# Gathering for expert choice: all low-rank rows split ahead of the loop, and probabilities picked by the fp32r selection matrix itself

## What was changed

The probabilities are kept as two fp32r parts in place of three bf16 parts, so that VectorE splits them in two operations in place of five. The bf16 copy `selb` of the selection matrix is gone; the fp32r matrix itself is the weights of the products with the probabilities, which have four columns each (two parts of the two experts) in place of 24, and VectorE adds the parts with one reduction for either half of the rows in place of four. The upper and lower parts of the low-rank rows are made for all half pairs without waiting for the gathering, in a buffer that is not used until later (`taps`). The loops over the pairs are written out.

```diff
--- before.py
+++ after.py
@@ -53,7 +53,7 @@
             pass_on = make_holder(nc, to_layer_2, side="right")
             keep["iota64"] = pass_on.sb("iota64", [P, CAP])
             keep["t_all"] = pass_on.sb("t_all", [P, NP, TILES * R])
-            keep["pr_all"] = pass_on.sb("pr_all", [P, NP, TILES, 3, E], BF16)
+            keep["pr_all"] = pass_on.sb("pr_all", [P, NP, TILES, 2, E], F32R)
             keep["lora_bt"] = pass_on.sb("lora_bt", [P, KD, R])
             layers_0_and_1(nc, t, scratch, keep)
             keep["y_all"] = hold.sb("y_all", [P, NP, Q, (E // 2) * D])
@@ -170,7 +170,6 @@
         tt = sb("tt", [R, N])
         sc = sb("sc", [P, TILES, E])
         pe_ = sb("pe_", [P, TILES, E])
-        prest = sb("prest", [P, TILES, E])
         pt = sb("pt", [E, N])
         x2tok = sb("x2tok", [P, TILES * D])
         carrier = sb("carrier", [P, 1])
@@ -625,7 +624,7 @@
                     for q in range(Q):
                         nc.vector.tensor_scalar(tt[:, q * S:(q + 1) * S], bank[2][0:R, q * S:(q + 1) * S], lrow[:, 1:2],
                                                 lmask[:, bass.ds(l + NP * q, 1)], ALU.add, ALU.mult).then_inc(tt_ready, 1)
-                SST = 8
+                SST = 5
                 if l is not None:
                     dve.wait_ge(sc_done, l + 1)
                     turned = bank[2][:, 0:TILES * (R + E)].rearrange("p (i n) -> p i n", i=TILES)
@@ -688,16 +687,10 @@
                 if l is not None:
 
                     dve.wait_ge(pr_ready, l + 1)
-                    parts = [keep["pr_all"][:, bass.ds(l, 1), :, part, :].rearrange("p o i e -> p (o i) e") for part in range(3)]
-                    nc.vector.tensor_copy(parts[0], sc[:]).then_inc(sstep, 1)
+                    hi, lo = (keep["pr_all"][:, bass.ds(l, 1), :, part, :].rearrange("p o i e -> p (o i) e") for part in range(2))
+                    nc.vector.tensor_copy(hi, sc[:]).then_inc(sstep, 1)
                     dve.wait_ge(sstep, SST * l + 4)
-                    nc.vector.tensor_tensor(prest[:], sc[:], parts[0], ALU.subtract).then_inc(sstep, 1)
-                    dve.wait_ge(sstep, SST * l + 5)
-                    nc.vector.tensor_copy(parts[1], prest[:]).then_inc(sstep, 1)
-                    dve.wait_ge(sstep, SST * l + 6)
-                    nc.vector.tensor_tensor(prest[:], prest[:], parts[1], ALU.subtract).then_inc(sstep, 1)
-                    dve.wait_ge(sstep, SST * l + 7)
-                    nc.vector.tensor_copy(parts[2], prest[:]).then_inc(sstep, 1)
+                    nc.vector.tensor_tensor(lo, sc[:], hi.bitcast(F32), ALU.subtract).then_inc(sstep, 1)
                     dve.wait_ge(pt_done, l + 1)
                     dve.wait_ge(pt_free, 16 * l + 16)
                     nc.vector.tensor_copy(pt[:], bank[6][0:E, :]).then_inc(pt_ready, 1)
@@ -977,9 +970,7 @@
         tg, tge, g_all = w["tg"], w["tge"], w["g_all"]
         best = sb("best", [P, CAP])
         place_t = sb("place_t", [P, HT, NP, Q, E])
-        tstage = sb("tstage", [P, Q, HT, 2 * LR], F32R)
         sel = sb("sel", [P, Q, HT, E, CAP], F32R)
-        selb = sb("selb", [P, Q, HT, E, CAP], BF16)
         work = [sb(f"work{i}", [P, S]) for i in range(2)]
         taken = sb("taken", [P, S])
         zeros = sb("zeros", [P, S])
@@ -999,7 +990,6 @@
         pt_done = sem("place_t_done")
         place_t_ready = sem("place_t_ready")
         sel_ready = sem("sel_ready")
-        selb_ready = sem("selb_ready")
         thi_ready = sem("thi_ready")
         tlo_ready = sem("tlo_ready")
         tg_done = sem("tg_done")
@@ -1009,7 +999,10 @@
         block = ctx.enter_context(nc.Block())
 
         def by_tokens(j, q):
-            return keep["t_all"][:, bass.ds(j, 1), q * HT * R:(q + 1) * HT * R].rearrange("p o (h r) -> p (o h) r", h=HT)[:, :, 0:LR]
+            return keep["t_all"][:, j, q * HT * R:(q + 1) * HT * R].rearrange("p (h r) -> p h r", h=HT)[:, :, 0:LR]
+
+        def staged(j, q):
+            return keep["l3"]["taps"][:, q, j, 0:HT, :]
 
         @block.sync
         def _(sp):
@@ -1026,10 +1019,10 @@
 
         @block.gpsimd
         def _(pool):
-            with pool.Fori(0, NP) as j:
+            for j in range(NP):
                 for q in range(Q):
                     pool.wait_ge(thi_ready, Q * j + q + 1)
-                    nc.gpsimd.tensor_tensor(tstage[:, q, :, LR:2 * LR], by_tokens(j, q), tstage[:, q, :, 0:LR].bitcast(F32),
+                    nc.gpsimd.tensor_tensor(staged(j, q)[:, :, LR:2 * LR], by_tokens(j, q), staged(j, q)[:, :, 0:LR].bitcast(F32),
                                             ALU.subtract).then_inc(tlo_ready, 1)
 
         @block.vector
@@ -1075,10 +1068,8 @@
                     par = q ^ half
                     rows = slice(CAP * half, CAP * half + CAP)
 
-                    parts = bank[2 + q][rows, 0:E // 2 * 3 * E].rearrange("p (x a e) -> p x a e", x=E // 2, a=3)
-                    parts = parts.rearrange("p x a (f b) -> p x b f a", b=2)
-                    for ep in range(E // 2):
-                        nc.vector.reduce_sum(g_all[rows, ep, par, bass.ds(j, 1)], parts[:, ep, par, ep, :], AX_X)
+                    parts = bank[2 + q][rows, 0:E // 2 * 4].rearrange("p (x a b) -> p x b a", x=E // 2, a=2)
+                    nc.vector.reduce_sum(g_all[rows, :, par, j], parts[:, :, par, :], AX_X)
 
             def select(j):
                 for q in range(Q):
@@ -1088,11 +1079,10 @@
                     for hh in range(HT):
                         nc.vector.tensor_tensor(
                             sel[:, q, hh, :, :], iota64[:, :].unsqueeze(1).to_broadcast([P, E, CAP]),
-                            place_t[:, hh, bass.ds(j, 1), q, :].rearrange("p o e -> p (o e)").unsqueeze(2).to_broadcast([P, E, CAP]),
+                            place_t[:, hh, j, q, :].unsqueeze(2).to_broadcast([P, E, CAP]),
                             ALU.is_equal).then_inc(sel_ready, 1)
 
-            select(0)
-            with dve.Fori(1, NP) as j:
+            for j in range(NP):
                 select(j)
             for q in range(Q):
                 dve.wait_ge(g_done, Q * (NP - 1) + q + 1)
@@ -1101,32 +1091,21 @@
         @block.scalar
         def _(act):
             def upper(j, q):
-                nc.scalar.copy(tstage[:, q, :, 0:LR], by_tokens(j, q)).then_inc(thi_ready, 1)
+                nc.scalar.copy(staged(j, q)[:, :, 0:LR], by_tokens(j, q)).then_inc(thi_ready, 1)
 
             def take(j, q):
                 got = bank[q][:].rearrange("r (e h s) -> r e h s", h=Q, s=CAP)
                 for half in range(Q):
-                    nc.scalar.copy(tg[:, :, q ^ half, bass.ds(j, 1), half, :].rearrange("r e o s -> r e (o s)"),
+                    nc.scalar.copy(tg[:, :, q ^ half, j, half, :],
                                    got[:, :, half, :]).then_inc(tg_ready, 1)
 
-            def select(j, q):
-                act.wait_ge(sel_ready, Q * HT * j + HT * (q + 1))
-                nc.scalar.copy(selb[:, q, :, :, :].rearrange("p h e s -> p (h e s)"),
-                               sel[:, q, :, :, :].rearrange("p h e s -> p (h e s)").bitcast(F32)).then_inc(selb_ready, 1)
-
-            for q in range(Q):
-                upper(0, q)
-            for q in range(Q):
-                select(0, q)
-            with act.Fori(0, NP - 1) as j:
+            for j in range(NP):
+                for q in range(Q):
+                    upper(j, q)
+            for j in range(NP):
                 for q in range(Q):
                     act.wait_ge(tg_done, Q * j + q + 1)
-                    upper(j + 1, q)
                     take(j, q)
-                    select(j + 1, q)
-            for q in range(Q):
-                act.wait_ge(tg_done, Q * (NP - 1) + q + 1)
-                take(NP - 1, q)
 
         @block.tensor
         def _(pe):
@@ -1144,20 +1123,18 @@
                         pe.wait_ge(tg_ready, Q * Q * j + Q * q - Q)
                     for hh in range(HT):
 
-                        m = nc.tensor.matmul(bank[q][:], tstage[:, q, hh, :], sel[:, q, hh, :, :].rearrange("p e s -> p (e s)"),
+                        m = nc.tensor.matmul(bank[q][:], staged(j, q)[:, hh, :], sel[:, q, hh, :, :].rearrange("p e s -> p (e s)"),
                                              start=hh == 0, stop=hh == HT - 1)
                     m.then_inc(tg_done, 1)
-                    pe.wait_ge(selb_ready, Q * j + q + 1)
                     for ep in range(E // 2):
                         for hh in range(HT):
-                            m = nc.tensor.matmul(bank[2 + q][:, ep * 3 * E:(ep + 1) * 3 * E],
-                                                 selb[:, q, hh, 2 * ep:2 * ep + 2, :].rearrange("p h s -> p (h s)"),
-                                                 keep["pr_all"][:, bass.ds(j, 1), q * HT + hh, :, :].rearrange("p o a e -> p (o a e)"),
+                            m = nc.tensor.matmul(bank[2 + q][:, ep * 4:(ep + 1) * 4],
```

(5 more changed lines are left out.)

## What the kernel has to compute

```python
# x: (16 sequences, 256 tokens, 256)
def _L2_cond_ref(x, language_ids, lora_A, lora_B, lang_embed):
    ...
    t = jnp.einsum('bsd,brd->bsr', x, A)                  # rank 16, 4 languages
    lora_out = jnp.einsum('bsr,bdr->bsd', t, Bm) * SCALING
    return lora_out + emb[:, None, :]

def _L2_ffn_ref(x, gate_w, w1, w2):
    n, t, d = x.shape
    k = int(EXPERT_CAP * t / NUM_EXPERTS)                 # 2.0 * 256 / 8 = 64
    scores = jnp.einsum('ntd,de->nte', x, gate_w)
    probs = jax.nn.softmax(scores, axis=-1)
    probs = jnp.transpose(probs, (0, 2, 1))
    g, m = jax.lax.top_k(probs, k)                        # each expert picks k tokens
    xin = jax.vmap(lambda xb, mb: xb[mb])(x, m)           # the gather
    h = jax.nn.gelu(jnp.einsum('nekd,edf->nekf', xin, w1))
    h = jnp.einsum('nekf,efd->nekd', h, w2)
    weighted = g[..., None] * h
    ...                                                   # scatter-add back to the tokens

x = x + _L2_ffn_ref(_L2_cond_ref(x, itok_B_0_3, ...), ...)
```

## The kernel as it stood

| | before |
|---|---|
| median of 3 executions | 1421.48 us |
| profiled execution, its time / its span | 1421.85 us / 1420.0 us |
| TensorE matmul busy | 1212.6 us (85%) |
| VectorE busy | 988.3 us (70%) |
| ScalarE busy | 626.4 us (44%) |
| GpSimd busy | 329.9 us (23%) |
| gathering, from the first `sel` to the experts' first instructions | 692.5 to 729.9 us |

### Profiler output for the unedited kernel

One profiled execution on the slowest core, in us unless ns is written; L12 is line 12 of the kernel. 1 busy time (PEld: TensorE's weight loads), 2 busy tenths in 40 slices (PEclk: granted clock), 3 DMA queues, 4 the chain that ended last, 5 costly groups with the idle time before them and its releaser, 6 DMA issues. The chain is left out here.

```text
span 1420.0 us, 19450 instructions
## 1 busy us (share of the span) xinstructions
PE 1212.6 (85%) x6034; PEld 937.5 (66%) x6034; DVE 988.3 (70%) x1982; ACT 626.4 (44%) x1136; POOL 329.9 (23%) x282
## 2 busy tenths in 40 slices
PE   0989999999999999866369799999966999999985
PEld 0666767676767676644138688888954777777763
DVE  5868696969696868252876965555545888888785
ACT  1124434343434353432354445555643456555452
POOL 3120413132322212122142233333312111111000
PEclk9989999999999999978559999999987999999998
DMA  4321121212212101000120211111033222122100
GB/s 131 119 60 60 60 75 60 74 59 65 69 45 89 45 30 60 30 16 15 70 88 32 89 60 60 60 53 36 1 93 86 67 67 81 47 61 73 34 15 30
DMA packets 55592, 84.07 MB, mean 59 GB/s; under 512 B 13005, under 2 KB 45789, under 8 KB 51189
## 3 DMA queue, kind: packets, MB, share of 16 engines
q1 hardware_dynamic: 48608, 75.12, 17.4%
q10 hardware_dynamic: 6932, 8.30, 1.7%
HBM read 74.75 MB, written 8.65 MB: 59 GB/s over the span
## 5 line engine op out<-in xcount | busy, mean ns | idle before, releaser
L1444 DVE TENSOR_TENSOR hid_lo<-hid,hid_hi 128x512 fp32r<-128x512 f32 x128 | 93.5, 734 | 100.2 <-ACT hid_hi L1346 99.9
L1345 ACT ACTIVATE hid<-bank 128x512 f32<-128x512 f32 x128 | 76.4, 597 | 140.8 <-PE bank L1268 140.8
L1285 PE MATMUL bank<-w2hi,hid_hi 128*128 128x256 f32 x512 | 131.1, 288 | 4.5 <-ACT hid_hi L1346 4.5
L1939 PE MATMUL bank<-hc_part,taps 128*128 128x512 f32 x504 | 133.9, 411 | 0.0
L1285 PE MATMUL bank<-w2lo,hid_hi 128*128 128x256 f32 x512 | 129.7, 285 | 0.0
L413 ACT ACTIVATE hid<-bank 128x512 f32<-128x512 f32 x64 | 38.1, 596 | 191.2 <-PE bank L747 188.0
L747 PE MATMUL bank<-hg_part,wproj 128*128 128x512 f32 x384 | 115.1, 435 | 8.5 <-DVE hg_part L586 5.0
L1939 PEld LDWEIGHTS bank<-hc_part,taps 128*128 128x128 f32 x504 | 95.1, 193 | 23.4 <-issue 2.7
L1285 PEld LDWEIGHTS bank<-w2hi,hid_hi 128*128 128x128 f32 x512 | 98.8, 193 | 15.5 <-ACT hid_hi L1346 7.7
L747 PE MATMUL bank<-du_part,wfc 128*128 128x512 f32 x384 | 105.9, 417 | 0.3 <-DVE mean_r L603 0.3
L747 PE MATMUL bank<-xa_part,w 128*128 128x512 f32 x384 | 100.9, 402 | 4.5 <-DVE xa_part L723 4.2
(11 more groups left out here) (255 smaller groups left out, 2693.9 us busy)
## 6 DMA issues: line engine op xcount, KB each, us to landing
w1raw<-in_L_ffn_w SPq DMA_DIRECT2D x8, 1024.0 KB, 5.5
w2raw<-in_L_ffn_w SPq DMA_DIRECT2D x8, 1024.0 KB, 4.8
w1e<-in_L_ffn_w SPq DMA_DIRECT2D x8, 1024.0 KB, 4.8
w2e<-in_L_ffn_w SPq DMA_DIRECT2D x8, 1024.0 KB, 4.8
places_b<-places SPq DMA_DIRECT2D x32, 256.0 KB, 4.6
xc<-in_xp SPq DMA_DIRECT2D x32, 129.0 KB, 2.1
xu<-in_xp SPq DMA_DIRECT2D x32, 128.0 KB, 2.3
xd<-in_xp SPq DMA_DIRECT2D x32, 128.0 KB, 2.3
```

The costliest lines, as they stand in the source:

```text
L1285: nc.tensor.matmul(sums_of(place, i), hid_hi[:, g % 2, i * P:(i + 1) * P], wpart[:, c, :], start=c == 0 and i % 2 == 0 and wpart is w2hi, ...
L1345: nc.scalar.activation(hid[:, g % 2, :], bank[g % 2][:], ACT.Gelu_apprx_tanh)
L1444: nc.vector.tensor_tensor(hid_lo[:, g % 2, :], hid[:, g % 2, :], hid_hi[:, g % 2, :].bitcast(F32), ALU.subtract).then_inc(lo_ready, 1)
L1939: return nc.tensor.matmul(out, lhsT, rhs, start=start, stop=stop)
```

## Forecast, written ahead of the run

TensorE was to replace VectorE as the gathering's bound, saving 2 to 5 us, or 11 with a raised clock, plus perhaps 1 us in the first layers. The forecast, 1414 us, lay between both clock cases, range 1404 to 1422.

## Measured

New time over old: 1.0037, so close to no change.

| | before | after |
|---|---|---|
| median of 18 executions each | 1421.39 us | 1426.82 us |
| lowest to highest | 1417.85 to 1428.10 | 1419.56 to 1433.00 |
| profiled execution, its time / its span | 1421.85 / 1420.0 us | 1427.68 / 1425.5 us |
| gathering, first `sel` to the experts' table load | 692.48 to 729.93: 37.5 us | 695.74 to 738.87: 43.1 us |

The ratio of after to before is 1.0037, with a 95% interval of 1.0022 to 1.0052. In the two profiles the gathering grew by 5.7 us, which is about what the medians grew by, 5.4 us. What lies ahead of it is 3.3 us longer in the profile of the changed kernel, and what lies behind it 3.4 us shorter. So the length of the stage is compared here.

What follows compares the result with a forecast made beforehand.

Steps and rivals of the forecast that it cites:

- The bound: In the gathering, VectorE (busy 5.84 of 6.00 us) bounds before; TensorE bounds after, at 2.0 to 2.2 us a half pair.
- What VectorE and the waits gain: In the gathering, without copy, GpSimd splitting and six of eight reductions, VectorE needs 1.5 to 1.6 us a half pair.
- The price of an fp32r weight load: On TensorE in the gathering, about 0.145 us a load, so 1.16 us for the eight of a half pair.
- The clock: In the gathering, denser TensorE raises its clock from 0.50; VectorE bounds at 1.6 us, 11 us less; four in ten.
- The first layers: Splitting the probabilities shrinks from five operations to two; of 8 x 0.6 us perhaps 1 us shows.
- The other side: In the gathering, fp32r loads cost 0.25 us unoverlapped, TensorE 3.0 us a half pair, kernel 1432 us; slower: 0.07.

## Review

### Why the prediction was wrong

The prediction was 1414 us (1404 to 1422) and forecast a faster kernel; the kernel took 1426.82 us and is slower by 0.37% (0.22 to 0.52). The price put on TensorE's weight loads is the step that failed. The steps, one by one:

- **The bound.** The gathering works through 16 half pairs, each one sequence of 256 tokens. The prediction had VectorE full there before the change (5.84 of 6.00 us) and TensorE as the new bound after it. That held: after it TensorE is busy 40.87 of 41.00 us in the gathering and VectorE 24.30.
- **What VectorE and the waits gain.** It put VectorE at 1.5 to 1.6 us a half pair, without GpSimd beside it and with two reductions in place of eight. Measured: 1.29 + 0.34 us, so the reductions took 0.34 where 0.2 was put, which cost nothing as long as TensorE was the bound. With the bf16 weights and the three bf16 parts of the probabilities put back and everything else of the change kept, a half pair took 1.69 us, the gathering 28.9 us, against 37.5 in the kernel before, and the kernel 1411.46 us.
- **The price of an fp32r weight load: the step that failed.** It was put at 0.145 us, from a row in which two fp32 loads of the kernel before took 0.29 us together, so eight at 1.16 us and TensorE at 2.0 to 2.2 us a half pair. In the changed kernel the eight pairs of load and matmul took 1.70 us, 0.213 each, and eight of 0.213 with two products of 512 columns (0.427 each) make 1.71 + 0.85 = 2.56 us, what the trace shows. TensorE was sized 0.36 to 0.56 us too small, 6 to 9 us over 16 half pairs, which is most of the way from a gathering 2 to 5 us shorter to the measured 5.7 us longer. The rest is mostly what lies outside the half pairs, the first selection and the last reduction: the stage is 43.1 us and 16 x 2.56 is 41.0, and the new half pair was set against an average of 2.3 us that has such a part in it (the steady half pairs before took about 2.2). The 0.29 us were no rate: the two loads started 0.07 us apart on a TensorE that had nothing before them, and most of the time is the length of the second. A rate is read from the starts of many in a row. (The 0.34 us that the prediction read for eight bf16 loads and matmuls are those of the loads alone; with the matmuls it is 0.44, a small matter here.)

  The profile of the kernel before had better rows. In the gathering itself two fp32r loads took 0.50 us (first row below), 0.25 for one load, so the same reading of another row gave nearly twice the 0.145. And there was a long row: eight fp32 loads of 128 columns, each with a matmul of only 76 columns behind it, took 0.97 us in a stretch with the granted clock at 1.00. They start 0.11 us apart, which makes 0.22 at half the clock, an estimate that takes the load to go with the clock, and close to the 0.213 that was to come.

```profile
704.93 0.50 PEld L1147 LDWEIGHTS bank<-sel,tstage 128*128 128x128 f32 x2 [0.90 <-POOL tstage L1032]
665.51 0.97 PEld L747 LDWEIGHTS bank<-turn_tt,tt 68*128 68x128 f32 x8 [0.45 <-DVE tt L626]
665.51 1.11 PE L747 MATMUL bank<-turn_tt,tt 68*128 68x76 f32 x8 [0.21 <-DVE tt L626]
```

- **The clock.** Four chances in ten were given to the denser TensorE raising its granted clock. It stayed at 0.50 from the first product to the last, 41 us of a TensorE shown busy all the time. With 256 columns streamed behind each load instead of four, on the same loads and waits, it rose to 1.00 within about 5 us of the first product, and the kernel took 1414.51 us against 1425.13 for the kernel before. So the condition did not come true: the change adds loads, with next to no columns behind them, and in this kernel that did not raise the clock. The worth was put too high as well: with the raised clock the gathering was 6.4 us shorter than before and not 11, at 1.72 us a half pair where 1.6 was put, with the low clock up to the rise and some 2 us outside the half pairs.
- **The first layers.** The shorter splitting of the probabilities was to show with perhaps 1 us. No run shows whether it did: in four profiles with the shorter splitting the gathering begins at 687.7 to 695.7 us, in three with the longer at 692.5 to 696.0 us, and a difference of 1 us is lost in that.
- **The other side.** The way to a slower kernel was seen, with the load at 0.25 us, 3.0 us a half pair and 1432 us, but it was left outside the range. The load cost 0.213, nearer to that than to the 0.145 of the sum, and the half pair 2.56 us.

The main cause of the slower kernel: the products with the probabilities load the selection matrix as fp32r instead of bf16, eight loads a half pair, behind which only four columns run; at the low clock they cost 1.70 us instead of 0.37, and make TensorE the bound at 2.56 us. Three runs show it from three sides. With the bf16 weights back in the changed kernel the gathering fell from 43.1 to 28.9 us; with four of the eight loads it fell to 30.9 us; and with the fp32r products alone put into the kernel before it rose from 37.5 to 47.8 us, and the kernel to 1433.90 us. That it is the load and not the matmul behind it, two things show. With matmuls of 256 columns in place of four a half pair took the same 2.56 us while the clock was at 0.50, so columns and load overlap. And in the changed kernel the first two small matmuls of a half pair start only 0.07 us apart, the first one's load having run under the product of 512 columns, while the others, whose loads have nothing to run under, start 0.21 us apart. The early splitting and the written-out loops alone took 2.6 us off the gathering (1419.53 us; ratio 0.9983, 0.9959 to 1.0007), and the single reduction, with products of 6 columns in place of 24, 5.9 us more (34.8 to 28.9); the fp32r weights took 14.2 us back.

Of the weight load the Trainium skill's page "TensorE: Matmul & The Clock Gate", section "Weight-path perf modes — Fast Weight Load (FWL) and DoubleRow", says that the fast load is used for 128 weights whose type is not fp32. The traces agree in kind: eight pairs with bf16 weights took 0.37 us and with fp32r weights 1.70 us, at the same granted clock of 0.50. The same page, section "LDWEIGHTS (loading the stationary operand)", has a load take its number of columns divided by 1.2, 107 ns for 128 columns. Eight would be 0.85 us, an estimate from that page, and with it TensorE would need 1.7 us a half pair, also an estimate. Here a load of fp32r took 213 ns at 1.2 GHz, twice that, and the measurement decides.

### What to carry to other kernels

Before a bf16 operand becomes an fp32 or fp32r one on the weight side, price its loads by the rate at which a long row of such loads starts, not by the busy time of one or two, and at the clock of the stage where they will run: in this kernel the pairs in the row started 0.027 us apart as bf16 and 0.213 as fp32r, both at 1.2 GHz. Here the fp32r load was hidden under a matmul of 256 or 512 columns, and behind one of four columns it was paid in full. So a copy on an engine with time to spare (here 1.04 us of ScalarE) can be cheaper than eight slow loads. And when a change has several parts, measure each by itself: here two parts together took 8.5 us off the gathering, and the third added 14.2.

### What was not expected of the hardware

- TensorE was shown busy for 40.87 of 41.00 us, its weight loads for 37.81, and was granted 0.50 of its clock all the time. The same program with matmuls of 256 columns in place of four was granted 1.00 after about 5 us and did more work in less time: 31.1 us of gathering instead of 43.1. In this kernel TensorE's busy time was no sign that its clock would rise.
- At 1.2 GHz eight fp32r loads of 128 columns started 0.213 us apart with a matmul of 256 columns behind each, as with one of four, and the half pair took 2.56 us both times: the 256 columns cost nothing beside the load.
- With bf16 weights the same pairs of load and small matmul started 0.027 us apart at the same clock, an eighth of the 0.213 us of fp32r.
